# The first head pair's first steps in a ramp of two attentions: order of the work on three engines

**Trace summary.** The page is one execution under the profiler, slowest core; times in us unless marked ns, Lnnn a source line. Parts: engine busy times, 40 slices in busy tenths (PEclk is TensorE's granted clock), DMA queues, the critical chain, the costliest instruction groups (busy, mean ns, idle before and its releaser), DMA issues.

```text
span 572.9 us, 12552 instructions; the slowest of 8 cores (566.9 to 572.9 us)
## 1 busy us (share of the span) xinstructions
PE 519.5 (91%) x4856; PEld 419.0 (73%) x4880; DVE 466.0 (81%) x866; ACT 353.1 (62%) x838; POOL 230.6 (40%) x159
## 2 busy tenths in 40 slices
PE   7979799999968987699999989889899999989796
PEld 7869799999956675366776656668766767666686
DVE  5999999999999787988888966568888888866353
ACT  3837676767542555577777666657387678746342
POOL 1015376342252645546554420426554455501111
PEclk8979899999997998899999999999999999989899
DMA  6992100000002000000000002000100000000001
GB/s 193 211 304 96 46 21 1 2 1 2 2 1 84 12 1 9 20 20 20 20 20 20 2 20 84 2 0 12 28 10 20 20 21 20 20 2 1 1 1 37
DMA packets 13404, 20.18 MB, mean 35 GB/s; under 512 B 3097, under 2 KB 8610, under 8 KB 13346
## 3 DMA queue, kind: packets, MB, share of 16 engines
q1 hardware_dynamic: 13346, 19.38, 12.3%
HBM read 13.81 MB, written 0.52 MB: 25 GB/s over the span
## 4 chain that ended last, share of the span: by engine, by line
PE 41%; DVE 13%; ACT 8%; issue 6%; POOL 1%; ACTq 0%; DVEq 0%; POOLq 0%
PE bank L1345 6%; PE bank L1076 6%; PE bank L740 4%; ACT early L1508 4%; PE bank L1774 3%; PE bank L1375 2%; PE bank L1348 2%; PE bank L732 2%; PE bank L1417 2%; PE bank L1331 2%; DVE nmax L1652 2%; PE bank L1394 2%; PE bank L1362 1%; PE bank L1782 1%; PE bank L1094 1%
## 5 line engine op out<-in xcount | busy, mean ns | idle before, releaser
L1508 ACT ACTIVATE early<-bank,nmax 128x512 f32<-128x512 f32 (+3 forms) x128 | 66.2, 525 | 79.6 <-PE bank L1076 40.0
L624 PE MATMUL bank<-w,turned 128*128 128x128 f32 x576 | 73.6, 283 | 3.1 <-issue 3.1
L624 PEld LDWEIGHTS bank<-w,turned 128*128 128x128 f32 x576 | 70.6, 199 | 4.2 <-issue 3.2
L1652 DVE TENSOR_REDUCE nmax<-bank 128x2 f32<-128x1024 f32 (+1 forms) x64 | 51.2, 821 | 26.4 <-PE bank L1348 26.2
L472 ACT ACTIVATE turned<-bank,b 128x256 f32<-128x256 f32 x144 | 56.6, 480 | 22.0 <-PE bank L611 22.0
L765 POOL TENSOR_TENSOR work<-work,sint 128x512 f32<-128x512 f32 x28 | 37.2, 1344 | 74.6 <-ACT work L750 74.6
L113 POOL TENSOR_TENSOR nrm<-nrm,minus_half 128x16 f32<-128x16 f32 x16 | 58.9, 3684 | 4.5 <-DVE nrm L774 3.2
L565 POOL TENSOR_TENSOR acc<-acc,ys 128x256 f32<-128x256 f32 x32 | 26.9, 841 | 59.8 <-ACT ys L482 59.6
L1605 POOL TENSOR_TENSOR early<-v,rsum 128x512 f32<-128x512 f32 x16 | 27.2, 1701 | 54.5 <-DVE rsum L1659 54.5
L611 PE MATMUL bank<-xH,w1H 128*128 128x256 f32 x144 | 43.7, 304 | 0.0
L1076 PE MATMUL bank<-early 128*64 128x512 f32 (+3 forms) x256 | 41.5, 445 | 0.4 <-DVE kL L106 0.4
(11 more groups left out here) (290 smaller groups left out, 1470.0 us busy)
## 6 DMA issues: line engine op xcount, KB each, us to landing
v2s<-v SPq DMA_DIRECT2D x30, 130.0 KB, 2.3
w_raw<-in_w SPq DMA_DIRECT2D x3, 768.0 KB, 10.2
w<-in_w SPq DMA_DIRECT2D x3, 768.0 KB, 7.9
early<-early SPq DMA_DIRECT2D x8, 128.0 KB, 3.1
wqkv_raw<-in_wqkv SPq DMA_DIRECT2D x1, 768.0 KB, 5.5
turned<-in_wqkv SPq DMA_DIRECT2D x1, 768.0 KB, 4.8
x<-in_x SPq DMA_DIRECT2D x2, 256.0 KB, 4.0
woT<-in_woT SPq DMA_DIRECT2D x1, 512.0 KB, 9.4
```

Of the source, the lines that this page charges most:

```text
L624: ins = e.matmul(m["bank"][:, 4 + i % 2, n * P:(n + 1) * P], m["hact"][:, i % 2, f, n * P:(n + 1) * P], m["w2"][:, x, f, :], start=(f == 0 ...
L1508: ins = e.activation(m["p1"][:, h, KOFF[k]:KOFF[k] + KLEN[k]], m["bank"][:, FS + h, AT[k]:AT[k] + KLEN[k]], ACT.Exp, bias=m["nmax"][:, p % ...
L1652: ins = e.tensor_reduce(m["nmax"][:, p % 2, k, :], m["bank"][:, FS:FS + 2, AT[k]:AT[k] + KLEN[k]], AX.X, ALU.max, negate=True)
```

**Old kernel.**

| | before |
|---|---|
| runs | 575.92, 575.43, 573.46 us |
| median | 575.43 us |
| profiled execution | 574.72 us, span 572.9 us on its slowest core (2) |
| spans of the eight cores | 566.9 to 572.9 us |
| TensorE matmul busy | 519.5 us (91%) |
| VectorE busy | 466.0 us (81%) |
| ScalarE busy | 353.1 us (62%) |
| GpSimd busy | 230.6 us (40%) |
| chain of waits | PE 41%, DVE 13%, ACT 8%, issue 6% |

**Task.**

```python
x = L0_attn_x                                    # (16, 512, 128); two sequences a core
xn = _layernorm(x)                               # layer 0
x = x + _L0_attn_ref(xn, ...) * _silu(_L0_ffn_ref(xn, ...))

xn = _layernorm(x)                               # layer 1
# _L1_attn_ref: the mixer, 16 heads of 64
normed = xn * rsqrt(mean(xn * xn) + EPS)
q, k, v = heads(normed @ W_qkv.T + b_qkv)
scores = where(causal_mask, -inf, q @ k.T)
attn = softmax(scores, axis=-2)                  # over the queries
z = (attn @ v) @ W_o.T + b_o
# _L1_ffn_ref: two layers (DEPTH = 2) of local attention, windows of 64, 8 heads of 64, and a feed forward
h = shift_token(xn)
q, k, v = heads(h @ wqkv)
q, k = rotary_xpos(l2norm(q) * qs, l2norm(k) * ksc)
xn1 = xn + local_attention(q, k, v) @ wo         # then layer norm, feed forward; all of it twice
x = x + z * _silu(result of the two layers)
```

**Change tried.** The change touches layer 0 of the local attention alone. ScalarE takes pair 0's high parts at the start of step -1 instead of late in it, and waits there for the end of the stage before. VectorE takes pair 0's low parts at the start of step -1, in front of tile 1's `cosines`, and its first maxima directly behind them, in front of tile 1's `rotated`; before, the low parts stood there and the maxima at the start of step 0. TensorE makes pair 0's first scores in step -1, behind tile 1's values and in front of tile 0's `turn_heads`; before, they stood in step 0 behind tile 0's local scores. The eight `keep_clock` multiplications of step -1 are dropped.

```diff
 TensorE
             p = pair_of.get(i)
             if 0 <= i < TT:
                 scores(i)
-            if i == 0 and l == 0:
-                e.wait_ge(z["chunk_x_ready"], TT)
             if p is not None:
-                f_scores(p, 0)
+                if i or l:
+                    f_scores(p, 0)
                 if p % NHP:
                     pair_values(e, m, f, p - 1, FIRST_KEYS)
...
-            if i == -1 and l == 0:
-                keep_clock(e, m, FS, WARM_UPS[1])
             if i + 2 < TT and (l or i + 2):
                 values(e, m, z, i + 2)
+            if i == -1 and l == 0:
+                e.wait_ge(z["chunk_x_ready"], TT)
+                f_scores(0, 0)
 ScalarE
             p = pair_of.get(i)
+            if i == -1 and l == 0:
+                e.wait_ge(z["chunk_x_ready"], TT)
+                f_high(0)
             if p is not None:
                 f_exps(p, 0)
...
-            if i == -1 and l == 0:
-                f_high(0)
 VectorE
-            if p is not None:
+            if i == -1 and l == 0:
+                f_low(0)
+            if p is not None and (i or l):
                 f_maxima(p, 0)
...
             if i == -1 and l == 0:
-                f_low(0)
+                f_maxima(0, 0)
             if i + 2 < TT:
                 rotated(e, m, z, i + 2)
```

**Estimate beforehand.** The prediction took VectorE to bound the stretch from tile 1's squares sum to the first pair's second maxima. Gains of 0.30 + 0.41, some 0.7 us, off 575.43 gave about 574.7 us, between 572.4 and 577.2.

**After the run.** Run time stayed within half a per cent, up by 0.21%.

| | before | with the change |
|---|---|---|
| median | 575.11 us (22 runs) | 576.37 us (22 runs) |
| ratio, 95% interval | | 1.0021 (1.0011 to 1.0031) |
| spans of the eight cores in the profiled execution | 566.9 to 572.9 us | 570.2 to 575.8 us |

The kernel is slower by 0.21%, some 1.2 us (0.6 to 1.8).
First VectorE's timeline with the change: start, duration, what it is, and in brackets the idle time before it and its releaser. It answers to the earlier trace rows.

A forecast was written before the change was run, and what follows sets the result against it.

The forecast's parts named there:

- VectorE sets the pace, and the first exponentials come earlier: Tile 1's squares sum to second maxima: VectorE almost unbroken; ScalarE's first exponentials, off this path, start about 2 us sooner.
- The 0.82 us wait for the third scores: VectorE's wait at 244.58 us, predicted to go only if TensorE's clock is higher there; half counted, 0.41 us.
- The filler multiplications that the diff drops were not on the path: TensorE's dropped multiplications in step -1, claimed to be off the path; no time was counted for them.
- TensorE's work is otherwise the same, merely spread otherwise: Apart from the dropped filler, TensorE does the same work at other times; given with counting half of 0.82 us.
- The 0.30 us wait for the second scores: VectorE's wait before the first pair's second maxima, predicted to vanish as earlier exponentials ready the scores: 0.30 us gained.
- The strongest way to the other side: Clock falls at first scores before tile 0's turns, 2.71 us of TensorE work doubles: about 578.1 us; no separate chance.

**Why the prediction missed the direction.**

The prediction was 574.7 us, 0.7 us faster, within 572.4 to 577.2 us; measured were 576.37 us and a ratio of 1.0021, some 1.2 us slower. The main cause of the measured loss is the eight dropped filler multiplications, in the new order: without them TensorE fell to its lower clock in step -1 on all eight cores of the profiled execution, and the new order puts tile 0's head turns (transposes) and local scores behind the first scores in that slow stretch. With the filler put back and nothing else changed, the ratio to the kernel before was 0.9969 (0.9951 to 0.9988), and the stretch from tile 0's rotation to the second pair's first maxima took 26.83 us on the mean of the cores, against 29.25 us with the change and 27.97 us before. In a second execution of the changed kernel itself one core kept the full clock without any filler, and its stretch took 26.67 us.

That the time lies inside the range is luck, as far as the working goes: the gain of the new order was put too low (0.7 us; 1.14 us in this stretch with the filler back), the part of the filler, 29.25 - 26.83 = 2.42 us, was put at nothing, and the range was wide enough for both.

- **VectorE sets the pace, and the first exponentials come earlier: right up to tile 0's local maxima, where VectorE then waits for TensorE.** The exponentials started 2.3 us sooner on the core compared. The reordering by itself is worth more than the 0.7 us forecast: with the clock kept up by the filler, the stretch was 1.14 us shorter than before.
- **The 0.82 us wait for the third scores shrinks when TensorE has its higher clock there: right.** It fell to 0.19 us, and from the second maxima to the third it was 3.85 us instead of 4.82. That TensorE would have its higher clock there was counted by half, without a reason from a row.
- **"The filler multiplications that the diff drops were not on the path": the step that failed.** The prediction put them at nothing. None of their 1.15 us was on the chain of waits, but the clock of what follows hung on them. Tile 0's turns went from 1.09 to 1.92 us and the local scores from 1.10 to 1.99 us; VectorE got a new wait of 1.10 us on six of eight cores, and on seven the second pair's projection ran at the lower level in whole or in part (0.63 instead of 0.40 us a product).
- **"TensorE's work is otherwise the same, merely spread otherwise": wrong for the same reason.** The 0.30 us wait for the second scores, which should have gone, became 0.59 us, since the local scores and tile 2's queries and keys stood in front of them, for the most part at the lower clock. With the filler back it was gone on seven of eight cores, so the reordering itself does what was said of it.
- **The strongest way to the other side was named and is what happened**: the clock falls where the first scores stand in front of tile 0's turns, and VectorE waits. Its price of 2.71 us was too high: the wait for the slowed work was 1.10 us, more was lost at the second pair, and the whole stretch grew by 1.28 us on the mean of the cores, since the reordering gains at the same time. It got no chance of its own.

The order alone is not the cause, nor is the missing filler alone. With the old order and no filler the clock fell on seven of eight cores too, the local scores took 1.99 us there, VectorE did not wait for them, and the kernel was not slower (ratio 0.9985, 0.9975 to 0.9995). With the new order, no filler, but tile 0's turns in front of the first scores, the first scores ran at the lower clock on six cores, the wait was gone on all eight, and the ratio was 0.9974 (0.9960 to 0.9989).

Open stays why the second pair's projection falls to the lower level on seven cores of the changed kernel: it follows an idle gap of about 1.9 us, but core 5 had the same gap and kept its clock. So does why the clock falls in step -1 on one core and not on another with the same gaps. Open is also why the old order without filler came out 0.9 us faster though this stretch was 0.2 us longer in it. And the changed kernel was timed apart from the variants that have a ratio, each beside the kernel before, so a part of the chip in the ratios is not excluded; that the stretch gets longer and shorter with the clock is read from the traces.

**What to carry to other kernels.**

That no wait ends on a filler on TensorE does not put it off the path: read the granted clock of the stretch behind it, and price what follows at the lower level before dropping it. When work is put in front of a chain that another engine waits for, ask what it does to that chain at the lower clock; with the short transposes first the new wait was gone here without any filler.

**What the runs showed of the hardware.**

Cores that run one program in one execution do not get the same clock in the same stretch: with the filler put back, core 0 took 1.04 us for the turns and core 2 took 1.86 us, and their stretches from tile 0's rotation to the second pair's first maxima differed by 2.51 us. A difference of this size should be read from all eight cores, not from the slowest alone. And idle gaps do not decide it alone: with the change the clock fell on core 2 behind gaps of 1.17 and 2.02 us with a burst of 0.93 us between them, while core 7 in another execution of the same kernel had gaps of 1.22 and 2.02 us and kept the full clock. With eight small multiplications (1.15 us) in the first gap the turns ran at the full clock on six of eight cores, with the eight in the second gap on all eight.
